# Tree weights laid out group by group, 24 masked matmuls a tile, and scores of all groups at fixed addresses

## The diff under test

The core of the diff:

```diff
-        w1s = [sb(f"w1s_{part}", [P, GROUPS, COPIES, PLACES], F16) for part in ("hi", "lo")]
-        w2_p = sb("w2_p", [P, POSITIONS, 2, CH], F16)
+        w1s = [sb(f"w1s_{part}", [P, COPIES, PLACES, GROUPS], F16) for part in ("hi", "lo")]
+        w2_p = sb("w2_p", [P, 2, GROUPS * G_POSITIONS, CH], F16)
...
 upper_products
-                    for place, at in ((M1, group_of[i] + BLOCK_AT[1, 0]), (M2, group_of[i] + BLOCK_AT[2, k // 2]),
-                                      (M3, group_of[i] * 2 + (BLOCK_AT[3, k % 2] + k // 2))):
-                        for xh, wh in ((0, 0), (0, 1), (1, 0)):
-                            last = shared(z[:, place * CH:(place + 1) * CH], x_mask[c][:, k, xh, cols],
-                                          w2_p[:, bass.ds(at, 1), wh, :])
+                    first, step = UPPER_AT[k]
+                    at = bass.ds(group_of[i] * G_POSITIONS + first, 3, step=step)
+                    for xh, wh in ((0, 0), (1, 0), (0, 1)):
+                        last = shared(z[:, M1 * CH:A_PLACES * CH].rearrange("p (n c) -> p n c", c=CH),
+                                      x_mask[c][:, k, xh, cols], w2_p[:, wh, at, :])
...
 lower_products
-                    four = bass.ds(group_of[i] * 4 + (BLOCK_AT[4, 0] + k), 2, step=BLOCK_AT[4, 1] - BLOCK_AT[4, 0])
-                    for xh, wh in ((0, 0), (0, 1), (1, 0)):
-                        shared(z[:, 0:2, :], x_mask[c][:, k, xh, cols], w2_p[:, four, wh, :])
-                    for d5 in range(2):
-                        five = bass.ds(group_of[i] * 8 + (BLOCK_AT[5, d5] + 2 * k), 2)
-                        for xh, wh in ((0, 0), (0, 1), (1, 0)):
-                            last = shared(z[:, 2 + 2 * d5:4 + 2 * d5, :], x_mask[c][:, k, xh, cols], w2_p[:, five, wh, :])
+                    at = bass.ds(group_of[i] * G_POSITIONS + (UPPER + LOWER * k), LOWER)
+                    for xh, wh in ((0, 0), (1, 0), (0, 1)):
+                        last = shared(z, x_mask[c][:, k, xh, cols], w2_p[:, wh, at, :])
...
 path_scores
-                    shared(z, xb[:, i * P:(i + 1) * P], comb[:, :, bass.ds(group_of[i] + B_COLS, 1)].rearrange(
-                        "p n a -> p (n a)"), start=(i == 0))
+                    shared(z, xb[:, i * P:(i + 1) * P], comb[:, :, B_COLS:], start=(i == 0))
                     for k in range(COPIES):
                         for xh, wh in ((0, 0), (0, 1), (1, 0)):
-                            last = shared(z, x_mask[c][:, k, xh, cols], w1s[wh][:, bass.ds(group_of[i], 1), k, :].rearrange(
-                                "p a n -> p (a n)"))
+                            last = shared(z, x_mask[c][:, k, xh, cols], w1s[wh][:, k, :, :].rearrange("p n g -> p (n g)"))
...
 path_ways, on VectorE, in place of ScalarE's copy of the scores
+                link(v.tensor_tensor(of_group[:, :, :, :],
+                                     p_sc[:, js.start * n:js.stop * n].rearrange("p (i n g) -> p i n g", n=PLACES, g=GROUPS),
+                                     tile_in[:, js, :].unsqueeze(2).broadcast_to(each), ALU.mult))
+                link(v.tensor_reduce(sc[:, js, :], of_group[:, :, :, :], AX.X, ALU.add))
...
 the last piece of the weights: level 1 is copied for three more copies
+                        for part in range(2):
+                            last = v.tensor_copy(both[:, part, :, 1:COPIES, :], both[:, part, :, 0:1, :].broadcast_to(
+                                [P, GROUPS, COPIES - 1, CH]))
...
 order of the tree on TensorE
-                sort(s, run, 1)
+                sort(s, run, 1, js=range(HALF))
                 spread(s, 0)
+                sort(s, run, 1, js=range(HALF, TILES))
                 spread(s, 1)
+                pe.wait_ge(s["slots_b_ready"], 1)
+                sort(s, run, 2)
                 for i in range(SLOT_TILES):
                     top_products(s, i, group_of)
-                    if i == 0:
-                        sort(s, run, 2)
                     upper_products(s, i, group_of)
```

More of the change, by code:

```diff
@@ L71 @@
 POSITIONS = GROUPS * SUB_PAIRS
+UPPER, LOWER = 10, A_PLACES
+G_POSITIONS = UPPER + COPIES * LOWER
+UPPER_AT = [(2 + k // 2 - k % 2 * 2, 2 + k % 2 * 2) for k in range(COPIES)]
 WHOLE, PIECE = 16, 4
@@ L80 @@
 BATCH_TILES = (slice(1, 3), slice(3, 5), slice(0, TILES, TILES - 1))
-BIAS_GAPS = [(36, 0), (36, 1)]
+BIAS_GAPS = [(36, 0), (36, 1), (37, 0)]
 N_BIAS_LOADS = 2 * 14
@@ L274, in tower @@
         sc = sb("sc", [P, SLOT_TILES, PLACES])
+        of_group = sb("of_group", [P, CHUNK, PLACES, GROUPS])
+        tile_after = sb("tile_after", [P, GROUPS, SLOT_TILES])
+        tile_in = sb("tile_in", [P, SLOT_TILES, GROUPS])
         way_4 = sb("way_4", [P, SLOT_TILES, 2])
@@ L295, in tower @@
         pre = [[banks[2], banks[3]], [banks[4], banks[5]]]
-        p_fc, p_xT = banks[6], banks[0].bitcast(F16)
+        p_fc, p_xT = banks[6], [banks[b].bitcast(F16) for b in (0, 0, 2)]
         p_decide = [banks[7], banks[1], banks[7]]
@@ L303, in tower @@
         p_sort = [pairs23, pairs01, pairs45]
-        p_keep = [pairs67] + [pairs45] * (2 * CHUNKS - 1)
+        p_keep = [pairs67, pairs23] + [pairs45] * (2 * CHUNKS - 2)
         p_y = [pairs23, pairs01]
@@ L333, in tower @@
                  "slots_spread slots_b_ready sorted_done xs_high_ready xs_low_ready xb_ready keep_spread keep_ready "
-                 "x_masked path_scores_done path_scores_copied path_ways_ready picked_ready abs_done gelu_done coef_ready y_done weighed_ready "
+                 "x_masked path_scores_done path_ways_ready picked_ready abs_done gelu_done coef_ready y_done weighed_ready "
                  "summed_once ys_by_pool ys_by_dve to_token_ready unsorted_done out_ready").split()
@@ L339, in tower @@
         weight_parts = [slice(a, b) for a, b in zip((0, W_AT["ih1"], W_AT["fc"]), (W_AT["ih1"], W_AT["fc"], WEIGHTS))]
-        N_POOL_EARLY, N_POOL_STATES, N_POOL_SETUP = 3, 5, 15
+        N_POOL_EARLY, N_POOL_STATES, N_POOL_SETUP = 3, 4, 15
         def full_of(l, n):
@@ L345, in full_of, with tree_weights @@
             return h_e[:, l, p % 2, :, :] if s == STEPS - 1 else h_f[l][:, :, :]
+        def tree_weights(at, n, part):
+            level, sib = w2_block(at)
+            at_of = at - BLOCK_AT[level, sib]
+            by_group = w2_p[:, part, :, :].rearrange("p (g n) c -> p g n c", n=G_POSITIONS)
+            below = by_group[:, :, UPPER:, :].rearrange("p g (k e) c -> p g k e c", e=LOWER)
+            full = w2_f[:, at:at + n, :]
+            if level == 5:
+                g, each = at_of // 8, slice(2 + 2 * sib, 4 + 2 * sib)
+                if n == 8:
+                    return (below[:, g, :, each, :].rearrange("p k e c -> p k (e c)"),
+                            full.rearrange("p (k e) c -> p k (e c)", e=2))
+                if n == 16:
+                    return (below[:, g:g + 2, :, each, :].rearrange("p g k e c -> p g k (e c)"),
+                            full.rearrange("p (g k e) c -> p g k (e c)", g=2, e=2))
+                k = at_of % 8 // 2
+                return (below[:, g, k:k + 2, each, :].rearrange("p k e c -> p k (e c)"),
+                        full.rearrange("p (k e) c -> p k (e c)", e=2))
+            if level == 4:
+                return below[:, at_of // 4, :, sib, :], full
+            if level == 3:
+                g = at_of // 2
+                each = slice(UPPER - COPIES + 2 * sib, UPPER - COPIES + 2 * sib + 2)
+                return (by_group[:, g:g + 2, each, :].rearrange("p g e c -> p g (e c)"),
+                        full.rearrange("p (g e) c -> p g (e c)", g=2))
+            if level == 2:
+                return by_group[:, :, UPPER - COPIES - 2 + sib, :], full
+            return by_group[:, :, 0, :], full
         def places_of(batch):
@@ L475, in _ @@
                 node_bias_rows(slice(B_COLS, B_PLACE), b1_rows)
-            sp.wait_ge(s_bp, 1)
+            sp.wait_ge(s_bp, 2)
             for half in range(2):
@@ L543, in _ @@
             pool.memset(xt[:, :, 3 * CH:], 0.0)
+            setup(pool.memset(comb[:, :, :], 0.0))
             setup(pool.memset(sel[:, :, :, :], 0.0))
@@ L571, in _ @@
             for part, of in enumerate(w1s):
-                nodes = weight("w1", part)[:, ABOVE:].rearrange("p (g n) -> p g n", g=GROUPS)
+                nodes = weight("w1", part)[:, ABOVE:].rearrange("p (g n) -> p n g", g=GROUPS)
                 for side in range(SIDES):
@@ L575, in _ @@
                     to, node = of[rows], nodes[rows]
[L576 to L579, removed]
+                    pool.tensor_copy(to[:, :, 0:UNMASKED, :], node[:, 0:UNMASKED, :].unsqueeze(1).broadcast_to(
+                        [CH, COPIES, UNMASKED, GROUPS]))
+                    pool.tensor_copy(to[:, :, M1, :], node[:, TOP + 1 + side:TOP + 2 + side, :].broadcast_to(
+                        [CH, COPIES, GROUPS]))
                     first = TOP + 3 + 2 * side
                     for half in range(2):
```

(111 more changed lines are left out.)

17 lines of the change are left out of this document (5 added, 12 removed).

## What the kernel has to compute

```python
h = conv(x)                                    # 16 taps, 64 channels
h = h + rnn(layernorm(h))                      # 2 layers, 256 hidden, tanh
flat_x = layernorm(h)                          # tokens x 64
for _ in range(8):
    score = flat_x . w1s[current] + b1s[current]
    current = current * 2 + (score > 0) + 1    # the next node of the token
out = h + sum over the 8 levels of
      (flat_x @ w2s[node] + b2s[node]) * gelu(|score|)
```

## The kernel as it stood

| what | before |
|---|---|
| device time, median of 3 | 168.44 us |
| the profiled execution: its time / span of its slowest core | 168.23 us / 166.5 us |
| spans of the eight cores | 163.1 to 166.5 us |
| TensorE busy / matmuls | 136.8 us (82%) / 2689 |
| TensorE weight loads busy | 117.7 us (71%) |
| VectorE busy | 96.1 us (58%) |
| GpSimd busy | 55.1 us (33%) |
| ScalarE busy | 46.4 us (28%) |
| chain that ended last | TensorE 72%, VectorE 15%, issue 4%, ScalarE 4% |
| matmuls with w_p in the tree, on the early words / on w_f | 216, mean 222 ns / 432, mean 222 ns |

### Profiler output for the unedited kernel

The page is one execution under the profiler, slowest core; times in us unless marked ns, Lnnn a source line. Parts: engine busy times, 40 slices in busy tenths (PEclk is TensorE's granted clock), DMA queues, the critical chain, the costliest instruction groups (busy, mean ns, idle before and its releaser), DMA issues.

```text
span 166.5 us, 6673 instructions; the slowest of 8 cores (163.1 to 166.5 us)
## 1 busy us (share of the span) xinstructions
PE 136.8 (82%) x2689; PEld 117.7 (71%) x2689; DVE 96.1 (58%) x294; ACT 46.4 (28%) x175; POOL 55.1 (33%) x170
## 2 busy tenths in 40 slices
PE   6937629949999999952389799999999999999940
PEld 6927618949999999841245589777898877897730
DVE  2497378945878985559696943475115355033360
ACT  3732136635666665520011502010011100000000
POOL 7480249895000000122710003752037350243600
PEclk9996995795999999995558996999857999789997
DMA  3974999960000000000000000000000000000001
GB/s 30 251 213 76 166 234 229 251 135 14 12 4 8 4 4 10 9 11 8 2 4 0 0 0 4 4 0 4 0 4 0 4 0 4 0 6 6 0 6 55
DMA packets 8908, 7.37 MB, mean 44 GB/s; under 512 B 3978, under 2 KB 7466, under 8 KB 8874
## 3 DMA queue, kind: packets, MB, share of 16 engines
q1 hardware_dynamic: 8476, 6.89, 19.2%
q10 hardware_dynamic: 398, 0.01, 0.1%
HBM read 6.59 MB, written 0.20 MB: 41 GB/s over the span
## 4 chain that ended last, share of the span: by engine, by line
PE 72%; DVE 15%; issue 4%; ACT 4%; DMA 1%; POOL 1%; DVEq 0%; POOLq 0%
PE pairs L1244 71%; DVE wc_p L673 2%; DMA ph<-phases_dram 1%; POOL rs L542 1%; DVE x_p L664 1%; ACT keep L1165 1%; DVE h_lo L730 1%; DVE xp L717 1%; ACT L1126 1%; DVE xt L842 1%; ACT h_hi L1150 1%; DVE trig L651 1%; DVE stats L697 1%; DVE total L971 0%; DVE xp L714 0%
## 5 line engine op out<-in xcount | busy, mean ns | idle before, releaser
L1244 PE MATMUL pairs<-h_hi,w_hi 128*128 128x49 f16 x492 | 35.5, 191 | 0.1
L1244 PE MATMUL pairs<-w_p,w_f 128*128 x432 | 30.8, 222 | 0.1
L1244 PEld LDWEIGHTS pairs<-w_p,w_f 128*128 128x128 f16 x432 | 25.8, 104 | 5.0 <-issue 0.2
L1244 PEld LDWEIGHTS pairs<-h_hi,w_hi 128*128 128x128 f16 x492 | 26.8, 100 | 3.2 <-issue 2.5
L1244 PE MATMUL pairs<-h_hi,w_lo 128*128 128x49 f16 x324 | 26.5, 185 | 0.3 <-issue 0.3
L1150 ACT ACTIVATE h_hi<-pairs 128x98 f16<-128x98 f32 x82 | 19.8, 256 | 20.6 <-PE pairs L1244 20.2
L960 DVE TENSOR_TENSOR weighed<-pairs,coef 128x384 f32<-128x384 f32 x18 | 10.0, 556 | 25.8 <-PE pairs L1244 18.9
L1244 PE MATMUL pairs<-h_lo,w_hi 128*128 128x49 f16 x324 | 24.0, 186 | 0.5 <-issue 0.3
L730 DVE TENSOR_TENSOR h_lo<-h_f,h_hi 128x98 f16<-128x98 f32 x52 | 13.8, 265 | 10.7 <-ACT h_f L1152 9.9
L1244 PEld LDWEIGHTS pairs<-h_hi,w_lo 128*128 128x128 f16 x324 | 18.9, 97 | 0.5 <-issue 0.4
L1244 PEld LDWEIGHTS pairs<-h_lo,w_hi 128*128 128x128 f16 x324 | 18.3, 97 | 1.2 <-DVE h_lo L730 0.4
(11 more groups left out here) (214 smaller groups left out, 269.2 us busy)
## 6 DMA issues: line engine op xcount, KB each, us to landing
w_f<-w_dram SPq DMA_DIRECT2D x4, 512.0 KB, 10.3
w_f<-w_dram SPq DMA_DIRECT2D x4, 256.0 KB, 12.1
early<-taps_dram SPq DMA_DIRECT2D x2, 256.0 KB, 5.8
early<-weights_dram SPq DMA_DIRECT2D x1, 512.0 KB, 7.7
w_f<-w_dram SPq DMA_DIRECT2D x4, 128.0 KB, 10.7
early<-weights_dram SPq DMA_DIRECT2D x1, 384.0 KB, 7.1
w2t_f<-w_top_dram SPq DMA_DIRECT2D x2, 192.0 KB, 3.9
w_f<-w_dram SPq DMA_DIRECT2D x6, 64.0 KB, 4.9
```

The costliest lines, as they stand in the source:

```text
L1244: return mm(z, w, x, start=start, stop=True, skip_group_check=True)
```

## On the chip

Faster: a run takes 18.0% less time than it did.

The change makes the kernel faster: 137.76 us (median of 4 runs, 137.50 to 138.26) against 168.27 us for the kernel before on the same chip, a ratio of 0.820 (95% interval 0.816 to 0.824). The forecast direction held, but 30.5 us came off where 24 to 25 were forecast, and the time lies just under the forecast range. Two of the four executions with the old order put back, further down, were in a slower state of the chip, so the difference given there is that of the lower two.

The account below looks back on a forecast made before the run. The prediction took TensorE to bound the nine slot tiles of the tree. It summed 19 (masked matmuls) + 5 (scores) - 3 (waits) + 4 (order) - 1 (copies) to 24 to 25 us gained, forecasting 144 us, range 138 to 151.

Parts of the forecast that it names:

- That TensorE bounds the tree: In the nine slot tiles, from about 91 to 159 us, TensorE hardly pauses and bounds the kernel.
- Masked matmuls: In each tile, 24 wider matmuls replace 72 and take 2.9 us instead of 5.0; 19 us gained over nine.
- Scores: A tile's 13 score matmuls, 1.13 us, need about 0.6 us with 48 columns at fixed addresses; 5 us over nine.
- The clock: In the tree, waits for VectorE could halve the clock, about 3.5 us more a tile, ending at 172 us; slower: 0.02.
- Mutual waits of TensorE and VectorE: In the tree, both engines near 13.5 us for three tiles sometimes wait for each other; 3 us taken off the gain.
- The order ahead of the tiles: Before the tiles, the earlier third sort, bucket choice on GpSimd and earlier rows bring 3 to 4 us.
- The copies in the recurrence: In the recurrence, the extra copies cost under 1 us.

## Looking back

### Why the prediction was right in its direction and 6 us too small

**The main cause of the outcome** is that the matmuls of the tree now take far fewer different operand addresses from the group's register. The tree, from its first product to its last unsort, went from 69.2 to 39.2 us, and its different register addresses, counted in kernel.py, from 450 to 171. With 72 masked matmuls a tile, each three on a slice of the weights of their own, the changed kernel took 164.7 us; with the same 72, all behind the register but at 16 different addresses in place of 44, 139.2 us; with fixed addresses 137.9 us (these two multiply by some wrong weights, but do the same work). Each further address went with about 0.12 us of TensorE's time (36 matmuls with 14, 20 and 24 of them: 1.9, 2.65 and 3.1 us), but 16 in 72 matmuls added nothing to the 3.22 us that these take at fixed addresses. The expectation of the run with 16 counts settings of an address: no run shows such a step or a number of them, only the time against the number of different addresses. Two steps of the prediction made it too small: the scores, put at 5 us and measured at 8.1, and the 3 us taken off for waits that did not come.

- **That TensorE bounds the tree: right.** Before, it hardly paused there; after, the chain is 25.06 us of TensorE without a break.
- **Masked matmuls, 2.1 us a tile, 19 us in all: right in size, wrong in its reason.** The prediction put 52 and 85 ns down to matmuls of 64 and 128 columns and expected wider ones to stream better. The sizes came from traced durations, so they held: 24 take 2.9 us. A tile with neither scores nor a spread of buckets went from 5.7 to 3.7 us, start to start. By difference the term is 18.6 us: the tree is 26.7 us longer in the kernel before than with the old order and the new matmuls, and the scores are 8.1 of that, each term with its share of the clock's falls. But at fixed addresses 36 of 128 columns also took only 2.0 us, so that the size came out right with the wrong reason is luck. The reason matters: cutting the matmuls up again in the new layout cost 26.2 us in the tree, where 36 of them take 20 different register addresses and in the kernel before 14.
- **Scores, 5 us: mis-sized, 8.1 us measured.** This is the first step that failed. The prediction took 43 ns for a matmul at a fixed address, from 12 matmuls in 0.51 us, which includes the length of one from start to end (0.18 us in the row of a single score matmul); the pace was 25 ns, so 13 scores take 0.33 us, not 0.6. That is 9 x 0.27 = 2.4 us. With the scores alone put back to addresses from the register, the tree took 8.1 us more, of which 5.8 us stood at the scores themselves and the rest goes with the clock, which the prediction left out. The pace was 25 ns for 12 columns as for 48 (13 in 0.33 us, with fixed addresses in both).
- **The clock: left out of the gain.** Before, the granted clock fell to 0.50 three times in the tree, each time within the scores or right behind them and for up to 6.8 us, and it is 1.00 through the tree after. With the scores by register put back it fell again, once or twice, and a fall was worth some 1.5 to 1.7 us. The prediction had the clock only as a danger. At the grant of 1.00, 12 matmuls of 384 columns took 1.95 us here, 0.16 us each; at 0.50 two took 0.64 us, 0.32 us each.
- **Mutual waits of TensorE and VectorE, 3 us off: failed.** The forecast put both near 13.5 us for three tiles. Three tiles take 12.8 us (top products of tile 3 at 104.16 us, of tile 6 at 116.92 us), TensorE waits for others 1.3 us in the whole tree, 1.16 us of that behind the last tile's products, and VectorE is 95% busy beside it from 110 to 120 us. VectorE still waits up to 2.3 us for the coefficients, 6.7 us in all, but TensorE does not stop for it; that the two pairs of PSUM banks are what keeps them apart is argued from the program and not tested. Nearly all of the 3 us stayed in the gain.
- **The order ahead of the tiles, 3 to 4 us: at its lower end or under it.** With it put back alone the stretches of the trace are 3.0 us longer (the tree 3.3 us on every core, the part ahead of it 0.3 us shorter), and the lower two of four executions 1.7 us.
- **The copies in the recurrence, under 1 us lost: none seen.** The last output rows begin at 72.8 us in the mean against 73.6 before; profiles of runs with the same front lie between 72.0 and 72.8 us, so no gain is claimed.

With the measured terms: 18.6 + 8.1 + 3.0 = 29.7 us, against 30.5 us between the medians. The first of them is what the other two leave of the tree's difference, so the sum shows only that little lies outside them.

### What to carry to other kernels

Where matmuls take operands at addresses from a register, count the different addresses, not the matmuls. Here 36 matmuls with 14, 20 and 24 of them took 1.9, 2.65 and 3.1 us, where 36 at fixed addresses took 1.05 us (64 columns) and 2.0 us (128), while 72 with 16 took the 3.22 us of fixed addresses. From these an estimate: the addresses set the pace where their number times 0.12 us exceeds the time of the columns. Laying the data so that one address serves a long run paid 25.3 us in the tree (16 for 44 in a tile), and computing all choices at fixed addresses and picking afterwards 8.1 us, even at four times the columns, as 12 and 48 columns both took 25 ns. The busy time of a profile did not show the difference as idle: TensorE was 10.00 of 10 us busy with 44 register addresses in a tile's masked matmuls and with 16. Take a pace from the distance between starts of repeating groups, never from a short group's length: 12 matmuls of 64 columns are 0.51 us long, and the next group starts 0.35 us after them (116.57 to 116.92 with the change).

### What the runs showed of the hardware

- The time of matmuls behind a register went with the number of different addresses: 72 with 16 took 3.22 us, just as with none; with 44 they took 6.01 us. Between 14 and 24 in 36 matmuls each further one went with about 0.12 us.
- The granted clock can fall to half while the profile calls TensorE fully busy: with the scores put back, a stretch of 2.00 of 2.00 us busy behind scores at register addresses (2.6 to 3.3 us for 36) was granted 0.50. With 72 masked matmuls of 64 and 128 columns at 44 register addresses a tile (6.01 us), and the scores at fixed ones, the clock stayed at 1.00 through the tree. Why the number of falls differs between cores of one run (one or two) wasn't found.
